# Sixteen weight loads moved from the SyncE queue to ScalarE's own queue

## The chip, the cores and the metric

The kernel runs on the 8 NeuronCores of one Trainium2 chip. Each core has its own program and its own engines (TensorE, VectorE, ScalarE, GpSimd, SyncE) and 16 DMA engines that move data between HBM and the core's SBUF; the cores don't exchange data. Two cores form a pair that computes one of four batch elements, each its own half of the query tokens. The metric is the device time of the slowest core, in microseconds (us); lower is better.

## What is computed

One block of a Perceiver-like model on x of 4 x 128 x 1024, with a context of 4 x 2048 x 1024, in single precision:

```
x = x + xattn(layernorm(x), mask, ctx, ctx, Wq, bq, Wk, bk, Wv, bv)
x = x + lightning_attn(layernorm(x), Wq, Wk, Wv, Wo, rms_w)
x = x + ffn(layernorm(x), w_gate, w_up, w_down, ln_weight)

xattn:  Q = x Wq' + bq;  the last 128 rows of keys and values are x Wk' + bk and x Wv' + bv,
        the other 1920 rows are ctx;  softmax(Q K' / 32 + mask) V
ffn:    h = silu(bit_linear(x, w_gate)) * bit_linear(x, w_up)
        out = bit_linear(rms_norm(h), w_down)
bit_linear(x, w): x rounded to 8 bits by row; w rounded to -1, 0, 1 with the scale 1 / mean(|w|) of the whole matrix
```

What matters here: a weight matrix of the FFN can be rounded only when all of it has been read, since its scale is a mean over the whole matrix.

## The kernel before

**Stages.** Per core: layer norm of the tokens and their transpose; the query projection with `Wq` (units `UQ`, 8 tiles); cross-attention over the context in four blocks (`KB`) of 512 keys (units `UC`, 15 tiles of 128 keys, with the new keys and values from units `UK` and `UV`, 8 tiles each); a second attention with its four 1024 x 1024 matrices (`wl`, 32 tiles); then the FFN: gate and up products, hidden row, down product. TensorE's program is one fixed order (from L965): keys 0, tokens, keys 1, `project(UQ)`, transposed query, keys 2 and 3, and then for each block b the function `scores(b)` (L930), half of the `UK` or `UV` projection (L902), and `block_values(b)`, which transposes the next block's keys (L908) and multiplies the values (L952) tile by tile.

**Ring loads.** Tiles of `wx`, `ctx` and `wl` are 128 x 1024 (512 KB, rows of 4 KB in a partition). They pass through a ring of 8 SBUF tiles (`ring`, L359), 4 in the later stages. The order of use and of load is the list `LOADS`, and before each reuse SyncE waits until TensorE has used the slot's last content (`unit_used`). Context tiles of a block stay in the ring from their transpose until their values are multiplied.

**FFN loads.** `w_gate`, `w_up` and `w_down` come as 16 tiles each, 128 x 2048 (1 MB, rows of 8 KB), named f = 0 to 15 (gate), 16 to 31 (up) and 32 to 47 (down), into `raw[f]` (L380). The gate tiles have SBUF room that nothing else uses before. Each is summed in absolute value when landed, by ScalarE (L445) or VectorE (L605); in block 2 of the attention the gate scale follows from the sums, ScalarE (L456) and VectorE (L644, L648) round the tiles in place, and up tiles are then loaded into the room that this frees (wait on `ternary`).

**Order of the loads.** All loads but two small ones are issued by SyncE in one program order, made by `dma_order`. The numbers in `GATE_BEFORE`, `UP_BEFORE` and `DOWN_BEFORE` say before which place of `LOADS` an FFN load goes out: gate loads at places 16 to 28, which is from `UC[4]` to `UV[0]`; up loads from place 39, right after the last `UV` tile; down loads at 67 and at the end. The mask blocks (`sc`, 256 KB each) go out behind `UC[3]`, `UC[7]` and `UC[11]`. ScalarE issues `decay` (`asb`, 512 KB) after the cross-attention and `lnw` later. ScalarE's program starts with `take_keys(0, 6)`, `take_tokens(0)` (copies to `keysT` and `xT`) and `take_keys(1, 0)`; then it waits for the query projection.

Of the kernel before, what the change touches and what calls it, by code (L numbers as in the profile page):

```python
# [2 lines left out]

# [64 lines left out]
GATE, UP, DOWN = 0, NG, 2 * NG  # L74
# [30 lines left out]
def dma_order():  # L105

    before = list(zip(GATE_BEFORE + UP_BEFORE + DOWN_BEFORE, FFN_ORDER))
    order = []
    for n in range(UNITS + 1):
        order += [("f", f) for b, f in before if b == n]  # L110
        order += [("a", k) for k in LOADS[n:n + 1]]
    return order


ORDER = dma_order()
MASK_AFTER = (UC[3], UC[3], UC[7], UC[11])

# [9 lines left out]
def build(nc, x_in, mask, ctx, wx, bqk, bv, wl, wf, lnw_in, rmsw, rot_cos, rot_sin, decay, ident_in, swap_in, out):  # L127
    es = ExitStack()
    with es:
        base = (nc.sbuf_base + 31) // 32 * 32  # L130

        def at(name, kib, shape, dt):
            return nc.alloc_sbuf_tensor_at(name, shape, dt, offset=base + int(kib * KIB))
# [5 lines left out]
        def f_room(f):  # L139
            m, n = divmod(f, NG)  # L140
            if m == 1 and n < FIRST_UP:
                return (188, 196, 144, 152)[n]
            if m < 2:
                return 8 * n
            return 8 * (n + FIRST_UP) if n < OVER_UP else (128, 136, 0, 8)[n - OVER_UP]

        raw = [at(f"ffn_raw{f}", f_room(f), [P, 2048], F32) for f in range(NF)]
# [92 lines left out]
        def sem(name):  # L240
            return es.enter_context(nc.semaphore(name))
# [12 lines left out]
        ffn_landed = [sem(f"ffn_landed{s}") for s in range(NG)]  # L254
# [173 lines left out]
        def _(act):  # L428
# [30 lines left out]
            def take_tokens(n):  # L459
                act.wait_ge(tx_done, 2 * n + 1)  # L460
                nc.scalar.copy(xT[:, 0:4, :].rearrange("p c t -> p (c t)"), ps[:, 4, :]).then_inc(xT_act, 1)

            def take_keys(t, b=4):

                cols = slice(t % BT * P, t % BT * P + P)
                act.wait_ge(keys_transposed, 2 * t + 1)
                if t < VT:
                    ins = nc.scalar.copy(keysT[:, 0:4, cols], ps[:, b, :].rearrange("p (c t) -> p c t", c=4))  # L468
                else:
                    for c in range(4):  # L470
                        ins = nc.scalar.activation(keysT[:, c, cols], ps[:, 4, c * P:(c + 1) * P], ACT.Identity,
                                                   bias=bias[:, EB + c:EB + c + 1])
                ins.then_inc(keysT_act, 1)


            take_keys(0, 6)
            take_tokens(0)
            take_keys(1, 0)
            act.wait_ge(unit_used, UQ[-1] + 1)
            nc.scalar.copy(stage[:, 0:512], ps[:, 2, :]).then_inc(q_act, 1)  # L480
# [700 lines left out]
```

## Time and profile before

| | |
|---|---|
| Time, median of 3 runs | 339.09 us (338.4 to 343.19) |
| Span of the profiled execution (slowest core, core 5) | 338.7 us |
| Spans of the cores | 328.4 to 338.7 us |
| TensorE busy | 265.2 us (78%) |
| TensorE weight loads | 127.0 us (37%), beside the matmuls |
| VectorE busy | 161.1 us (48%) |
| ScalarE busy | 171.8 us (51%) |
| GpSimd busy | 5.6 us (2%) |
| Read from HBM | 90.42 MB, 268 GB/s over the span |
| SyncE's queue (q1) | 90.13 MB |
| ScalarE's queue (q10) | 0.56 MB |

The profile is one execution, read on its slowest core. PE is TensorE, PEld its weight loads, DVE VectorE, ACT ScalarE, POOL GpSimd, SP SyncE; a name with q at its end (SPq, ACTq) is the engine's sequencer, which issues loads. L902 is line 902 of the kernel. Single-precision matmuls of 512 columns are recorded as two passes each, so a ring load in a projection shows as x4. A chain of waits goes back from the last instruction to what released it each time. Where DMA stands in it, the piece runs from the issue of a load to its landing.

### The profile page before, as it was taken

Reading aid. Unit: us, or ns where it says so; the run is one execution under the profiler, and the core shown is the slowest. Engines: PE = TensorE matmul, PEld = TensorE weight load, DVE = VectorE, ACT = ScalarE, POOL = GpSimd, SP = SyncE. Lnnn points to the kernel's source line nnn. Section 1 sums busy time; section 2 is a strip of 40 time slices with the busy share of each in tenths; the row PEclk is TensorE's granted clock in tenths of the full one; section 3 lists DMA queues with packets and bytes.
Section 4 is the critical chain, followed back from the end, with each engine's and each line's share of the span. In section 5 each row is a group of like instructions: output and inputs, shape, how many; then the busy total and the mean of one; then the engine's idle time right before and its main releaser. Section 6 shows DMA issues by size and latency. Waiting matters only on the chain.

```text
span 338.7 us, 2478 instructions; the slowest of 8 cores (328.4 to 338.7 us)
## 1 busy us (share of the span) xinstructions
PE 265.2 (78%) x880; PEld 127.0 (37%) x880; DVE 161.1 (48%) x212; ACT 171.8 (51%) x180; POOL 5.6 (2%) x16
## 2 busy tenths in 40 slices
PE   0898895999959999998669776678887497793554
PEld 0644443544434455443224222234373142351311
DVE  2202111154203647877910030048958917688895
ACT  1202064171515358954009994227599114888893
POOL 1000000000000000000000000000000001001000
PEclk9999986688868888888757779987977967699598
DMA  7969999999999855899997999983899999980001
GB/s 190 337 191 227 358 341 341 272 341 363 300 332 275 310 183 189 235 309 327 319 368 240 313 327 343 331 304 121 265 302 317 335 350 355 353 332 0 0 2 31
DMA packets 19196, 90.85 MB, mean 268 GB/s; under 512 B 2664, under 2 KB 2920, under 8 KB 13040
## 3 DMA queue, kind: packets, MB, share of 16 engines
q1 hardware_dynamic: 19024, 90.13, 81.0%
q10 hardware_dynamic: 160, 0.56, 0.5%
q8 instruction: 7, 0.11, 0.1%
q14 instruction: 5, 0.04, 0.0%
HBM read 90.42 MB, written 0.26 MB: 268 GB/s over the span
## 4 chain that ended last, share of the span: by engine, by line
PE 54%; DMA 23%; DVE 13%; issue 4%; ACT 3%; POOLq 0%; POOL 0%; SPq 0%; ACTq 0%; DVEq 0%
PE ps L902 25%; DMA ring<-wl 13%; DMA ring<-ctx 10%; PE ps L930 10%; PE ps L952 9%; PE ps L908 5%; DVE tern L648 3%; DVE w L644 2%; ACT junk L445 2%; PE ps L1050 1%; PE ps L891 1%; PE ps L1000 1%; PE ps L1024 1%; DVE absacc L605 1%; DVE hid L836 1%
## 5 line engine op out<-in xcount | busy, mean ns | idle before, releaser
L902 PE MATMUL ps<-ring,xT 128*128 128x512 f32 x192 | 102.5, 691 | 10.8 <-DMA ring<-wl 10.8
L445 ACT ACTIVATE junk<-ffn_raw 128x2048 fp8e4<-128x2048 f32 x37 | 70.7, 1910 | 33.2 <-DMA ffn_raw<-wf 31.5
L902 PEld LDWEIGHTS ps<-ring,xT 128*128 128x128 f32 x192 | 41.1, 220 | 69.3 <-issue 50.1
L456 ACT ACTIVATE w<-ffn_raw,wscale 128x2048 int16<-128x2048 f32 x33 | 63.7, 1996 | 4.7 <-DVE wscale L622 4.7
L648 DVE TENSOR_SCALAR tern<-w 128x2048 fp8e4<-128x2048 int16 (+1 forms) x48 | 48.5, 1045 | 4.7 <-ACT w L456 4.0
L952 PE MATMUL ps<-ring,pT 128*128 128x512 f32 x60 | 35.8, 736 | 1.5 <-DVE pT L722 1.5
L908 PE MATMUL ps<-ident,ring 128*128 128x128 f32 x120 | 21.2, 336 | 19.8 <-DMA ring<-ctx 17.9
L930 PE MATMUL ps<-keysT,qT 128*128 128x512 f32 x64 | 33.3, 681 | 0.9 <-DVE keysT L677 0.9
L468 ACT COPY keysT<-ps 128x512 f32<-128x512 f32 x15 | 8.8, 586 | 40.4 <-PE ps L908 40.4
L908 PEld LDWEIGHTS ps<-ident,ring 128*128 128x128 f32 x120 | 17.9, 174 | 27.5 <-issue 14.8
L677 DVE COPY keysT<-ps 128x512 f32<-128x512 f32 x15 | 10.3, 690 | 33.1 <-PE ps L908 33.1
L605 DVE TENSOR_REDUCE absacc<-ffn_raw 128x1 f32<-128x2048 f32 x11 | 24.8, 2279 | 2.6 <-DMA ffn_raw<-wf 2.5
L902 PE MATMUL ps<-ring,oT 128*128 128x512 f32 x32 | 18.9, 758 | 6.7 <-DMA ring<-wl 5.4
L930 PEld LDWEIGHTS ps<-keysT,qT 128*128 128x128 f32 x64 | 13.7, 216 | 19.1 <-issue 19.1
L644 DVE TENSOR_SCALAR w<-ffn_raw,wscale 128x2048 int16<-128x2048 f32 x14 | 17.9, 1280 | 0.0
L952 PEld LDWEIGHTS ps<-ring,pT 128*128 128x128 f32 x60 | 12.9, 236 | 12.9 <-issue 11.0
L1068 PE MATMUL ps<-tern,xqT 128*64 128x512 fp8e4 x128 | 15.9, 415 | 0.7 <-ACT xqT L559 0.7
L1097 PE MATMUL ps<-tern,hqT 128*64 128x512 bf16 x64 | 11.7, 491 | 5.0 <-DVE tern L648 4.1
L902 PEld LDWEIGHTS ps<-ring,oT 128*128 128x128 f32 x32 | 7.7, 248 | 17.3 <-issue 9.6
L767 DVE TENSOR_TENSOR rot<-ps,cosT 128x1024 f32<-128x1024 f32 (+1 forms) x2 | 2.4, 1215 | 21.8 <-PE ps L902 21.8
L495 ACT ACTIVATE sc<-sc,negmax 128x512 f32<-128x512 f32 x4 | 2.9, 718 | 16.0 <-DVE negmax L707 16.0
L1068 PEld LDWEIGHTS ps<-tern,xqT 128*64 128x64 bf16 x128 | 7.7, 120 | 8.5 <-issue 2.2
(133 smaller groups left out, 159.7 us busy)
## 6 DMA issues: line engine op xcount, KB each, us to landing
ffn_raw<-wf SPq DMA_DIRECT2D x48, 1024.0 KB, 14.2
ring<-wl SPq DMA_DIRECT2D x32, 512.0 KB, 9.2
ring<-wx SPq DMA_DIRECT2D x24, 512.0 KB, 10.5
ring<-ctx SPq DMA_DIRECT2D x15, 512.0 KB, 8.3
sc<-mask SPq DMA_DIRECT2D x4, 256.0 KB, 11.5
x<-x_in SPq DMA_DIRECT2D x1, 512.0 KB, 3.9
vnew<-bv SPq DMA_DIRECT2D x1, 512.0 KB, 5.5
asb<-decay ACTq DMA_DIRECT2D x1, 512.0 KB, 4.1
```

Source lines behind the costliest of these rows:

```text
L445: nc.scalar.activation(junk[:], raw[f][:], ACT.Abs, accum_out=absacc[:, f:f + 1], saturate=False).then_inc(abs_act, 1)
L456: nc.scalar.activation(w16[r], raw[r][:].rearrange("p (h c) -> p h c", h=2), ACT.Copy, scale=wscale[:, m:m + 1]).then_inc(round_act, 1)
L605: nc.vector.tensor_reduce(absacc[:, f:f + 1], raw[f][:], AX.X, ALU.add, apply_absolute_value=True).then_inc(abs_dve, 1)
L644: link(nc.vector.tensor_scalar(w16[r], raw[r][:].rearrange("p (h c) -> p h c", h=2), scale, 1.0, ALU.mult, ALU.min))
L648: nc.vector.tensor_scalar(tern[r][:, :, :], w16[r], -1.0, 1.0, ALU.max, ALU.min, **clamp).then_inc(ternary, 1)
L677: ins = nc.vector.tensor_copy(keysT[:, 4:8, cols], ps[:, b + 1, :].rearrange("p (c t) -> p c t", c=4))
L902: ins = nc.tensor.matmul(ps[:, b + h, :], lhs[:, c, :], ring[SLOT[units[c]]][:, 512 * h:512 * h + 512], start=(c == 0), stop=(c == EB - 1))
L908: ins = nc.tensor.transpose(ps[:, b + c // 4, (c % 4) * P:(c % 4 + 1) * P], src[:, c * P:(c + 1) * P], ident[:])
L930: ins = nc.tensor.matmul(ps[:, 6, :], qT[:, c, :], keysT[:, c, :], start=(c == 0), stop=(c == EB - 1))
L952: ins = nc.tensor.matmul(ps[:, 2 + h, :], pT[:, c, :], values[:, 512 * h:512 * h + 512], start=(c == 0), stop=(c == BT - 1))
L1068: ins = nc.tensor.matmul(ps[OWN * t:OWN * t + OWN, b + ic, :], xqT[:, c, :], tern[f][:, c % 2, 512 * t:512 * t + 512], start=(c == 0), sto ...
L1097: ins = nc.tensor.matmul(ps[OWN * h:OWN * h + OWN, 2, :], hqT[:, j, OWN * t:OWN * t + OWN], tern[f][:, ib % 2, 512 * h:512 * h + 512], sta ...
```

## The change

`dma_order` no longer puts gate loads (f below `UP` = 16) into SyncE's order. ScalarE issues all sixteen itself, in a row, after the copy of the first transposed tokens and ahead of `take_keys(1, 0)`. Source, target and semaphore of each load are the same as before; nothing else changes but six empty lines at the top, so line numbers after the change are smaller by 6.

```diff
@@ def dma_order():
     before = list(zip(GATE_BEFORE + UP_BEFORE + DOWN_BEFORE, FFN_ORDER))
     order = []
     for n in range(UNITS + 1):
-        order += [("f", f) for b, f in before if b == n]
+        order += [("f", f) for b, f in before if b == n and f >= UP]
         order += [("a", k) for k in LOADS[n:n + 1]]
     return order
@@ ScalarE's program
             take_keys(0, 6)
             take_tokens(0)
+            for f in range(GATE, UP):
+                act.dma_start(raw[f][:], wf[f]).then_inc(ffn_landed[f], 16)
             take_keys(1, 0)
             act.wait_ge(unit_used, UQ[-1] + 1)
             nc.scalar.copy(stage[:, 0:512], ps[:, 2, :]).then_inc(q_act, 1)
```

SyncE's order around the first gate loads, before, from the last two `UK` tiles of block 0 to the tiles `UC[4]` to `UC[7]` (`ffn_raw_49` is gate tile 0, `ring_193` to `ring_200` are the 8 ring tiles):

```order
L359 DMA ring_195<-wx 128x1024
L359 DMA ring_196<-wx 128x1024
L380 DMA ffn_raw_49<-wf 128x2048
L380 DMA ffn_raw_50<-wf 128x2048
L380 DMA ffn_raw_51<-wf 128x2048
L380 DMA ffn_raw_52<-wf 128x2048
L380 DMA ffn_raw_53<-wf 128x2048
L359 DMA ring_199<-ctx 128x1024
L380 DMA ffn_raw_54<-wf 128x2048
L359 DMA ring_200<-ctx 128x1024
L359 DMA ring_195<-ctx 128x1024
L359 DMA ring_196<-ctx 128x1024
```

The same place of SyncE's order after the change:

```order
L353 DMA ring_195<-wx 128x1024
L353 DMA ring_196<-wx 128x1024
L353 DMA ring_199<-ctx 128x1024
L353 DMA ring_200<-ctx 128x1024
L353 DMA ring_195<-ctx 128x1024
L353 DMA ring_196<-ctx 128x1024
L382 DMA sc<-mask 128x512
```

The `ctx` tiles now follow the `wx` tiles with nothing between. The same is so further on, where single gate loads stood between `UC[8]`, `UC[9]`, `UC[10]` and `UC[11]`.

ScalarE's start before (`keysT`, `xT` and `stage` are the copies named above):

```order
L468 COPY keysT<-ps 128x4x128
L461 COPY xT<-ps 128x512
L468 COPY keysT<-ps 128x4x128
L480 COPY stage<-ps 128x512
L484 ACTIVATE qT<-ps,bias 128x128 x4
```

ScalarE's start after the change (gate tiles 3 to 13 between, in a row):

```order
L462 COPY keysT<-ps 128x4x128
L455 COPY xT<-ps 128x512
L473 DMA ffn_raw_49<-wf 128x2048
L473 DMA ffn_raw_50<-wf 128x2048
L473 DMA ffn_raw_51<-wf 128x2048
...
L473 DMA ffn_raw_63<-wf 128x2048
L473 DMA ffn_raw_64<-wf 128x2048
L462 COPY keysT<-ps 128x4x128
L476 COPY stage<-ps 128x512
```

Sixteen issues stand between the copy of the first tokens and the copy of the second keys, with no wait among them.

## Rows read from the trace of the kernel before

**Rows 1.** The page's summary of the chain that ended last
```profile
PE 54%; DMA 23%; DVE 13%; issue 4%; ACT 3%; POOLq 0%; POOL 0%; SPq 0%; ACTq 0%; DVEq 0%
```

**Rows 2.** Stretch, length; busy us of five engines (instructions); clock, DMA share, GB/s
```profile
0.00:13.60 13.60, 3.84 (x17) 3.50 (x18) 3.38 (x7) 2.46 (x3) 1.18 (x8) 1.00 0.84 242
15.00:31.00 16.00, 15.56 (x34) 6.61 (x32) 1.10 (x2) 0.53 (x2) 0.00 (x0) 1.00 0.81 208
31.00:46.00 15.00, 12.58 (x45) 6.88 (x46) 4.23 (x10) 4.45 (x10) 0.00 (x0) 0.94 0.98 345
31.00:105.00 74.00, 62.93 (x180) 32.37 (x180) 18.45 (x27) 26.49 (x38) 0.00 (x0) 0.80 0.98 325
105.00:139.00 34.00, 33.71 (x99) 17.64 (x100) 20.62 (x26) 21.44 (x23) 0.00 (x0) 0.81 0.70 235
139.00:302.00 163.00, 128.71 (x422) 57.60 (x422) 86.75 (x102) 93.28 (x92) 2.78 (x6) 0.80 0.93 313
```

**Rows 3.** The chain in order of time: start us, us, what
```profile
15.35 15.22 PE ps L902 x32
...
46.08 10.73 DMA ring<-ctx
...
56.85 1.97 PE ps L908 x8
...
68.72 1.05 PE ps L908 x8
69.77 2.10 PE ps L952 x4
71.87 8.40 PE ps L930 x16
80.27 8.42 PE ps L902 x16
...
88.71 16.54 DMA ring<-ctx
...
108.66 8.40 PE ps L930 x16
...
125.73 0.53 PE ps L937 x4
```

**Rows 4.** SyncE's issues in order of time: start us, us, what
```profile
30.96 3.03 SPq L380 DMA_DIRECT2D ffn_raw<-wf  x5
46.08 0.33 SPq L359 DMA_DIRECT2D ring<-ctx  x1
...
266.39 3.57 SPq L380 DMA_DIRECT2D ffn_raw<-wf  x6
```

**Rows 5.** ScalarE in order of time: start us, us, what, idle before
```profile
11.77 0.59 ACT L461 COPY xT<-ps 128x512 f32<-128x512 f32 x1 [1.12 <-PE ps L891]
14.53 0.59 ACT L468 COPY keysT<-ps 128x512 f32<-128x512 f32 x1 [2.18 <-PE ps L908]
30.59 0.59 ACT L480 COPY stage<-ps 128x512 f32<-128x512 f32 x1 [15.47 <-PE ps L902]
```

**Rows 6.** Loads: issues, KB each, median us to landing; last the ring's three figures
```profile
ffn_raw<-wf SPq DMA_DIRECT2D x48, 1024.0 KB, 14.2
ring<-wl SPq DMA_DIRECT2D x32, 512.0 KB, 9.2
...
asb<-decay ACTq DMA_DIRECT2D x1, 512.0 KB, 4.1
...
DMA to landing us min/median/max: 3.4/9.5/22.2
```

**Rows 7.** Queues on core 6, 175.4 to 176.4 us: packets, MB, share of 16 engines
```profile
DMA packets 44, 0.23 MB, mean 229 GB/s; under 512 B 8, under 2 KB 8, under 8 KB 24
...
q1 hardware_dynamic: 28, 0.16, 55.2%
q10 hardware_dynamic: 16, 0.07, 43.4%
```

## The prediction

> **What bounds the kernel now.** First the summary of the chain that ended last [rows 1]: TensorE has 54% of the span and DMA 23%, and the DMA part is waits for `ring` tiles, from `wl` and from `ctx`. The TensorE part is single-precision matmuls that follow each other, so nearly all of the chain is "multiply a ring tile, or wait for one". Then the table by stage [rows 2]. From 31 to 105 us the 16 DMA engines have no pause (share 0.98) and move 325 GB/s. From 105 to 139 us they are busy at 0.70 (235 GB/s) while TensorE has no pause: attention is bound by TensorE there. From 139 to 302 us DMA is at 0.93 again. From 15 to 31 us DMA moves only 208 GB/s, because a ring tile can be loaded only once its slot is used up: this is the one early stretch with spare bandwidth.
>
> The chain in order of time [rows 3] says where a ring load comes too late. `UC[4]` is issued at 46.08 us and its keys start at 56.85; `UC[11]` is issued at 88.71 and its keys start at 105.29. The order of issue [rows 4] says why: five gate loads (5 MB) went into the SyncE queue at 30.96 us, and the other eleven stand between the later ring loads. One queue is served in order, so a ring load pays for each gate megabyte ahead of it. At 345 GB/s a gate load is 3.0 us and a ring load 1.5 us.
>
> **The change part by part.** Sixteen issues leave SyncE and go to ScalarE behind its copy of `xT`, which ends at 12.4 us [rows 5]. All their targets are free at the start, so there is no wait among them. A gate issue takes 3.03 us / 5 = 0.6 us [rows 4], so ScalarE is kept for 16 x 0.6 = 9.7 us, to 22.1 us. Behind them stands the copy of the second keys, at 14.53 us before [rows 5]. TensorE asks for it only after the query projection, whose result is taken at 30.59 us, so 8 us of cover remain: cost 0. Without that cover the issues would cost 22.1 - 14.5 = 7.6 us. On SyncE sixteen issues go away, and the engine only waits less; gain 0 by itself. The sums of the gate tiles (ScalarE and VectorE) get their data no later, since all 16 MB land sooner: 0.
>
> What counts is how 16.8 MB on ScalarE's queue and the ring loads on SyncE's share the same engines from about 13.6 us on (12.4 us, and 1.2 us for an issue to turn into packets, an estimate from a ring load's smallest landing of 3.4 us [rows 6] less its 1.5 us of data and a tail). The only place in this trace where both queues have work is the `decay` load. It landed in 4.1 us, where the `wl` tiles take 9.2 and FFN loads 14.2 [rows 6]: a queue does not stand behind the other's backlog. How it shares is to be read from one microsecond in which both have work [rows 7]: on core 6 SyncE's queue, with FFN rows of 8 KB, moves 0.16 MB in 28 packets, ScalarE's, with rows of 4 KB, 0.07 MB in 16 (both counts hold marks of a few bytes too). That is 2.3 to 1 in bytes, which fits turns by packet better than by byte. After the change it is the gate, 8 KB a row, against ring tiles, 4 KB a row, and by packets a ring load would get one third. From both sides: one third by packets, one half by bytes. I take one third, the nearer to core 6's 0.07 of 0.23 MB.
>
> [...]
>
> Now the sum. SyncE's queue up to `UC[7]` holds x 0.52, the identity 0.07, 20 ring loads of 0.524 and two mask blocks of 0.26 MB: 11.6 MB. Of these 242 GB/s x 13.6 us = 3.3 MB have gone at 13.6 us [rows 2], 8.3 MB are left. At one third, 8.3 MB let 16.6 MB of gate pass, so all of the gate goes ahead of `UC[7]`: 25.1 MB. For the rate I take 335 GB/s, between the 345 of 31 to 46 us and the 325 of 31 to 105 us [rows 2]. 25.1 / 335 = 75 us, so `UC[7]` is there at 88.5 us, with 1 us to land 89.5. Its keys and the last values are 1.05 + 2.10 us [rows 3]: block 0 ends at 92.6 us, against 71.87 before. On the way the query projection starves too: about 4.7 of its eight loads are still to come at 13.6 us, at 335 / 3 = 112 GB/s they take 4.7 us each, and `UQ[7]` lands near 36 us, where TensorE before took a load every 15.22 / 8 = 1.9 us [rows 3] and was through at 30.6.
>
> From there a gain comes back. The gate is through, so ring loads are alone: 8.40 + 8.42 + 0.53 us and four times 1.05 + 2.10 us = 29.95 us without a wait, where 108.66 - 71.87 = 36.8 us passed before. Block 2 starts at 122.5 us instead of 108.66: 13.9 us late. After the long wait of before the first keys took 1.97 us instead of 1.05 [rows 3]; about 1 us of that kind comes on top. Nothing later takes it back: the `up` loads stand behind the last `UV` load in the SyncE queue, and from there DMA is at 0.93 to the end of loading [rows 2]. Sum +15 us. The profiled span is 338.7 us, 0.4 below the median of 339.09; I put the +15 on the median: 354 us.
>
> **The rivals.**
> (a) Half and half by bytes; this one ends on the other side. A ring load takes 3.1 us at 168 GB/s. `UQ[7]` lands at 13.6 + (1.4 + 1.05) / 0.168 = 28.2 us, when it is needed; `UK[3]` lands at 50.6 us (6.2 MB), when TensorE gets to it; `UC[4]` goes out at 46 to 48 us and lands 5 us later, before 54.9. Block 0 ends near 70 us, `UC[11]` lands near 95 us, before TensorE gets to it, and block 2 starts at 100 us: 8 to 9 us early, 331 us. For it: the two pieces of waiting in the chain, 10.73 and 16.54 us [rows 3], would both be gone. Against it: core 6. The point where it turns: 29.95 us of work must end by 108.66, so block 0 must end by 78.7; 8.3 MB in 13.6 to 74.5 us is 136 GB/s, a share of 0.41.
> (b) No change: a share near 0.41 to 0.45, so that the early loss and the later gain cancel; 339 to 342 us. [...]
> (c) ScalarE is held at its issues because its queue takes only so much. Six gate loads on top of ring loads went out at 0.6 us each at 266.39 us [rows 4], so at least 6 MB fit. If no more did, the other 10.8 MB would have to drain first, at 223 GB/s 48 us, and the second keys would be copied at 64 us. TensorE needs them where the query result is taken, at 31.2 us before, and from there to the end of block 0 it took 40.7 us: block 0 would end near 105 us, 12 us later than in my sum, 366 us.
> (d) Two queues at once move less: core 6's stretch shows 229 GB/s in all [rows 7]. At 300 GB/s in place of 335 block 0 ends 9 us later, 363 us.
>
> **How the numbers follow.** Packets with the gate ahead (354, from 348 to 360): 0.50. (d): 0.08. (c): 0.06. (b): 0.18. (a): 0.18. A change of under 2% (6.8 us) can hardly be told from none. Faster by over 2%: (a), 0.18. Within: (b) and a little of the first, 0.20. Slower: 0.62. The range goes from 331 (leaving half of (a)) to 366 (leaving what (c) and (d) have above). The likeliest case alone is 348 to 360.
>
> **What the changed profile would show.** The ACTq row shows 16 issues from 12.4 us with the next copy near 22 us; if they stretch over tens of us it is (c). TensorE waits for `ring` from `wx` between 17 and 45 us, which it does nowhere before; if it doesn't, it is (a). The gate is landed by about 90 us on q10 with twice q1's bytes. The keys of `UC[4]` come near 75 us and block 0 ends near 92. The wait of 16.5 us for `UC[11]` is gone. DMA from 92 to 150 us is far from full. The stage from `wl` on keeps its length. The prediction is wrong if q1 gets 0.41 or more, or if the later stage makes up what the early one lost.

## The result and the profile after

| | before | after |
|---|---|---|
| Median of all executions, timed side by side | 339.83 us | 361.19 us |
| Ratio after / before, undisturbed executions | 1 | 1.0428 (95% interval 1.0359 to 1.0496) |
| Profiled execution | span 338.7 us | 356.74 us, span 354.9 us on core 4 |
| Mean span of the 8 cores | 333.6 us | 348.3 us |
| TensorE busy | 265.2 us (78%) | 268.4 us (76%) |
| SyncE's queue, ScalarE's queue | 90.13, 0.56 MB | 73.35, 17.34 MB |

The change makes the kernel 4.3% slower. On the 339.09 us of before that is 353.6 us (351.3 to 355.9); the prediction said 354. Two of the four executions of after (366.59 and 365.64 us, beside 356.74 and 354.7) were disturbed on one die and are not in the ratio. The changed kernel was timed once more beside the last two experiments below:

> The changed kernel once more, timed beside the next two. Every theory: about 354 us, some 4 to 5% over the kernel before; block 0's softmax ends near 99 us, block 2 starts near 126 us.

It came to 355.18 us against 343.55, ratio 1.035 (1.0288 to 1.0413), with block 0's softmax ended at 98.68 us and block 2 begun at 125.57 on core 1; the ratio is below the 4 to 5% that were expected.

The page of after: the summary of the chain that ended last, for [rows 1], and the loads, for [rows 6].

```profile
PE 50%; DMA 32%; DVE 11%; ACT 3%; issue 3%; POOLq 0%; POOL 0%; SPq 0%; ACTq 0%; DVEq 0%
...
ffn_raw<-wf SPq DMA_DIRECT2D x32, 1024.0 KB, 12.8
ffn_raw<-wf ACTq DMA_DIRECT2D x16, 1024.0 KB, 38.8
```

DMA's part of the chain grew from 23 to 32%. The table by stage of after (columns as in [rows 2], stages cut where block 0 ends, and blocks 2 and 3 begin):

```profile
15.00:31.00 16.00, 12.25 (x28) 5.23 (x26) 0.69 (x1) 0.00 (x0) 0.00 (x0) 1.00 1.01 336
31.00:46.00 15.00, 5.60 (x8) 1.86 (x8) 0.69 (x1) 0.32 (x1) 0.00 (x0) 0.73 0.99 334
46.00:92.00 46.00, 32.14 (x84) 16.16 (x84) 6.11 (x12) 12.85 (x20) 0.00 (x0) 0.75 0.99 323
92.00:126.00 34.00, 31.94 (x109) 16.97 (x110) 12.74 (x15) 16.18 (x21) 0.00 (x0) 0.95 0.50 164
126.00:151.40 25.40, 25.17 (x88) 13.25 (x87) 19.06 (x25) 18.88 (x22) 0.00 (x0) 1.00 0.52 170
151.40:318.00 166.60, 135.96 (x423) 61.48 (x423) 88.81 (x104) 95.59 (x96) 2.78 (x6) 0.74 0.94 310
```

The slack of 15 to 31 us is filled (336 against 208 GB/s), and the same bandwidth stands idle later: 164 and 170 GB/s from 92 to 151 us. The gate bytes now go ahead of ring tiles that TensorE needs sooner. The chain of after in order of time, with the first matmuls of each block's scores (L926, before L930):

```profile
18.43 12.83 DMA ring<-wx
...
34.95 38.48 DMA ring<-wx
...
77.29 14.83 DMA ring<-ctx
...
92.16 1.56 PE ps L904 x8
93.72 2.94 PE ps L948 x4
96.66 0.87 PE ps L904 x8
97.53 1.72 PE ps L948 x4
99.25 6.87 PE ps L926 x16
...
126.15 6.88 PE ps L926 x16
...
151.41 7.40 PE ps L926 x16
```

A ring tile now needs 12.8, 38.5 and 14.8 us where the chain stands on it. The account, against [rows 3] and, for block 3, its row `138.90 8.40 PE ps L930 x16` in the same view of before: block 0 ends at 99.25 us instead of 71.87 (+27.4), block 2 begins at 126.15 instead of 108.66 (+17.5), block 3 at 151.41 instead of 138.90 (+12.5), and the end comes 16.2 us later (354.9 and 338.7). So 27.4 us were lost, 9.9 came back in block 1, 5.0 in block 2, and 3.7 went again behind. These are two cores, the slowest of each kernel. In the mean over the eight cores, taken at the first scores matmul of the next block, block 0 ends at 97.06 us (94.7 to 99.1 by core) instead of 69.82 (68.9 to 71.7), block 2 begins 17.8 us later, block 3 12.6, and the end comes 14.7 us later. Where a difference of a few us matters below, these means are given.

Why tiles are late is in the counts of both queues from 20 to 60 us:

```profile
DMA packets 2594, 13.21 MB, mean 330 GB/s; under 512 B 422, under 2 KB 422, under 8 KB 1416
...
q10 hardware_dynamic: 1331, 9.64, 70.8%
q1 hardware_dynamic: 1262, 3.56, 28.4%
```

The packets are nearly one to one, the bytes 2.7 to 1. By the sizes in the trace, ScalarE's queue has 1177 packets of 8 KB there, and SyncE's 738 of 4 KB (`ring`), 256 of 2 KB (two mask blocks) and 128 of 64 bytes (`bias`): each is one row. The other 294 are marks of 4 bytes. The shorter rows are why the ring's queue gets 0.27 of the bytes and not a third: with 4 KB in each of its 1122 rows it would have 4.60 of 14.24 MB, 0.32.

Such counts alone would fit turns of a whole load as well as turns of a row, since every large load here has 128 rows. The load of `bias` tells them apart: its 128 rows of 64 bytes take 11 ns each at most. From 31.8 to 34.5 us, where most of SyncE's packets are such rows:

```profile
q10 hardware_dynamic: 111, 0.80, 87.0%
q1 hardware_dynamic: 109, 0.09, 10.9%
```

Behind 118 of the 128 rows a packet of ScalarE's queue begins 6 to 8 ns after the row's start (core 4; at random moments of that stretch one does so in 11%), and the rows stretch over 6.9 us. In turns of a whole load a row of `bias` would mostly be followed by the next one. So one turn is one row, down to 64 bytes. The longer rows took turns in the same way: behind 251 of the 256 mask rows, and behind 1364 of the 1386 `ring` rows of 20 to 85 us, a packet of ScalarE's queue begins 3 to 5 ns before the row's recorded end (at random moments one does so in 9%).

ScalarE did not get away from its issues as planned either, which its rows in order of time show:

```profile
12.12 33.52 ACTq L473 DMA_DIRECT2D ffn_raw<-wf  x16
45.68 0.58 ACT L462 COPY keysT<-ps 128x512 f32<-128x512 f32 x1 [32.98 <-issue]
46.16 0.59 ACT L476 COPY stage<-ps 128x512 f32<-128x512 f32 x1
```

Sixteen issues took 33.52 us, not 9.7. Issue by issue, nine took 0.39 to 0.65 us each and the others, from 17.3 us on, 3.3 to 5.1 us each. What TensorE waited for, from 15 to 126 us (total, times, longest):

```profile
PE ps L898 <- DMA ring<-wx: 12.4, 6, 4.3
PE ps L904 <- ACT stage L476: 9.3, 1, 9.3
PE ps L904 <- DMA ring<-ctx: 3.7, 2, 2.0
```

The middle row is the price of ScalarE's stop, if the ring would not have taken those 9.3 us anyhow. That was the first question for the experiments.

### The profile page after: what moved, and what is told of

It is laid out like the page before. It is cut to its first block, busy times and chain, and to the rows that moved or that the text cites. A ratio compares the mean times of both kernels' runs of the same rounds, so it can differ in the third digit from the quotient of the medians.

```text
span 354.9 us, 2478 instructions; the slowest of 8 cores (343.5 to 354.9 us)
## 1 busy us (share of the span) xinstructions
PE 268.4 (76%) x880; PEld 127.8 (36%) x880; DVE 160.7 (45%) x212; ACT 172.0 (48%) x180; POOL 5.6 (2%) x16
## 3 DMA queue, kind: packets, MB, share of 16 engines
q1 hardware_dynamic: 16720, 73.35, 63.3%
q10 hardware_dynamic: 2464, 17.34, 14.5%
## 4 chain that ended last, share of the span: by engine, by line
PE 50%; DMA 32%; DVE 11%; ACT 3%; issue 3%; POOLq 0%; POOL 0%; SPq 0%; ACTq 0%; DVEq 0%
PE ps L898 21%; DMA ring<-wx 14%; DMA ring<-wl 11%; PE ps L948 8%; DMA ring<-ctx 6%; PE ps L926 6%; PE ps L1064 4%; PE ps L904 4%; DVE tern L644 3%; DVE w L640 2%; PE ps L1020 1%; PE ps L1046 1%; ACT w L450 1%; PE ps L1029 1%; PE ps L887 1%
## 5 line engine op out<-in xcount | busy, mean ns | idle before, releaser
L898 PE MATMUL ps<-ring,xT 128*128 128x512 f32 x192 | 107.6, 717 | 22.5 <-DMA ring<-wx 12.4
L898 PEld LDWEIGHTS ps<-ring,xT 128*128 128x128 f32 x192 | 42.0, 227 | 84.1 <-issue 49.1
L904 PE MATMUL ps<-ident,ring 128*128 128x128 f32 x120 | 19.8, 320 | 16.5 <-DMA ring<-ctx 13.0
L948 PE MATMUL ps<-ring,pT 128*128 128x512 f32 x60 | 30.7, 643 | 1.8 <-DVE pT L718 1.8
L926 PE MATMUL ps<-keysT,qT 128*128 128x512 f32 x64 | 30.8, 637 | 0.9 <-DVE keysT L673 0.9
L904 PEld LDWEIGHTS ps<-ident,ring 128*128 128x128 f32 x120 | 16.7, 165 | 22.8 <-issue 17.2
L898 PE MATMUL ps<-ring,oT 128*128 128x512 f32 x32 | 20.0, 796 | 4.1 <-DMA ring<-wl 2.9
L926 PEld LDWEIGHTS ps<-keysT,qT 128*128 128x128 f32 x64 | 13.0, 205 | 17.6 <-issue 17.5
L1064 PE MATMUL ps<-tern,xqT 128*64 128x512 fp8e4 x128 | 17.5, 445 | 0.7 <-ACT xqT L555 0.7
L1093 PE MATMUL ps<-tern,hqT 128*64 128x512 bf16 x64 | 13.0, 544 | 4.7 <-DVE tern L644 3.8
L948 PEld LDWEIGHTS ps<-ring,pT 128*128 128x128 f32 x60 | 11.3, 206 | 11.9 <-issue 9.3
## 6 DMA issues: line engine op xcount, KB each, us to landing
ffn_raw<-wf SPq DMA_DIRECT2D x32, 1024.0 KB, 12.8
```

The lines of the kernel that those rows point to most:

```text
L898: ins = nc.tensor.matmul(ps[:, b + h, :], lhs[:, c, :], ring[SLOT[units[c]]][:, 512 * h:512 * h + 512], start=(c == 0), stop=(c == EB - 1))
L904: ins = nc.tensor.transpose(ps[:, b + c // 4, (c % 4) * P:(c % 4 + 1) * P], src[:, c * P:(c + 1) * P], ident[:])
L926: ins = nc.tensor.matmul(ps[:, 6, :], qT[:, c, :], keysT[:, c, :], start=(c == 0), stop=(c == EB - 1))
L948: ins = nc.tensor.matmul(ps[:, 2 + h, :], pT[:, c, :], values[:, 512 * h:512 * h + 512], start=(c == 0), stop=(c == BT - 1))
L1064: ins = nc.tensor.matmul(ps[OWN * t:OWN * t + OWN, b + ic, :], xqT[:, c, :], tern[f][:, c % 2, 512 * t:512 * t + 512], start=(c == 0), sto ...
L1093: ins = nc.tensor.matmul(ps[OWN * h:OWN * h + OWN, 2, :], hqT[:, j, OWN * t:OWN * t + OWN], tern[f][:, ib % 2, 512 * h:512 * h + 512], sta ...
```

## The experiments

Two theories stood at the start. Theory S (share): the ring's packets take turns with the gate's, gate packets are twice as long, and the ring load is what TensorE waits for; ScalarE's stop hides behind it. Theory H (hold): ScalarE's stop is a large part of the loss. Rivals of S were that the early bytes cost so much because two queues work at once, or that it is the bytes themselves, whatever their queue. Every variant computes the same output. Times of block starts are those of the first scores matmuls in the chain of waits, on the profile's slowest core, unless another core is named.

**Half of the gate at the old place, half later.** ScalarE issues eight gate loads where the change has sixteen, and eight behind `take_keys(3)`.

```diff
-            for f in range(GATE, UP):
-                act.dma_start(raw[f][:], wf[f]).then_inc(ffn_landed[f], 16)
+            load_gate(0, 8)
             take_keys(1, 0)
@@
             take_keys(3)
+            load_gate(8, 16)
```

> Sixteen gate loads on ScalarE's queue as in the changed kernel, but eight at its place and eight only behind the copies of keys 2 and 3 (near 53 us in the trace after), so that ScalarE should not be held at its issues while TensorE waits for the copy of the query result. Theory S (ring loads get one third of the bytes, and the ring loads set the end of block 0): the wait of 9.3 us for ScalarE's copy goes, but TensorE then waits as long for UK and UC tiles; the gate queue is never empty for long, block 0 ends within 3 us of 99 us, total 352 to 356 us, ratio to before 1.035 to 1.05. Theory H (the held ScalarE is what costs): block 0 ends 9 us earlier, near 90 us, total 345 us, ratio 1.016.

Measured: 353.72 us, before on the same chip 339.47, ratio 1.031 (1.0207 to 1.0413). ScalarE's queue:

```profile
11.47 4.48 ACTq L472 DMA_DIRECT2D ffn_raw<-wf  x8
...
51.03 4.63 ACTq L472 DMA_DIRECT2D ffn_raw<-wf  x8
```

Eight loads go out without a stop, and TensorE waits for no ScalarE copy. Still block 0 ends at 91.89 us on core 0 and block 2 begins at 118.78. The first eight loads were through near 51 us, and until the next ones took effect the ring had the engines nearly to itself: from 51 to 55 us q1 moved 1.21 MB and q10 0.15. Block 0 ends 7.4 us earlier than in after on the slowest cores, and 4.5 in the mean (92.56 against 97.06). This could be the hold or the gap; the run with ten loads first, below, tells them apart.

**Rows of 4 KB instead of 8 KB.** The same two groups, each gate load cut into two loads of 1024 columns, so that its rows are as long as the ring's.

```diff
+                    for h in range(2):
+                        act.dma_start(raw[f][:, 1024 * h:1024 * h + 1024], wf[f][:, 1024 * h:1024 * h + 1024])
```

> As x1, but each gate tile is loaded as two loads of half its columns, so that gate rows have 4 KB like ring rows (32 issues instead of 16). Same bytes, same queue, same places. Theory S (engines take turns by row packet): the two queues get equal bytes, about 165 GB/s each where both have work, in place of 110 and 225; ring loads keep up, block 0 ends at 68 to 74 us, block 2 starts near 98 us, total 328 to 333 us, ratio 0.97. If the share is not set by the row size (turns by load, or a fixed preference for one queue), q1 keeps one third and the total is that of x1.

Measured: 364.5 us (360.32 to 369.05), about 7% over the 339.47 of before. The expectation missed, since the sixteen half loads were held just as sixteen whole ones were:

```profile
10.26 25.34 ACTq L473 DMA_DIRECT2D ffn_raw<-wf  x16
...
42.62 38.95 ACTq L473 DMA_DIRECT2D ffn_raw<-wf  x16
```

Again nine went out quickly, now with half the bytes, 4.7 MB instead of 9.4. The limit is one of loads (or their rows), not of bytes. ScalarE, held until 81.6 us, came late with the exponential of block 0, and TensorE waited 24.4 us for it. The run is no test of theory H for the changed kernel, but it shows what a hold costs once no wait for the ring covers it. It does test the share: from 35 to 50 us, with gate and ring rows of one length, both queues moved nearly the same.

```profile
DMA packets 1350, 4.43 MB, mean 295 GB/s; under 512 B 144, under 2 KB 144, under 8 KB 1349
...
q10 hardware_dynamic: 672, 2.45, 54.3%
q1 hardware_dynamic: 677, 1.96, 43.4%
```

Packets are 1 to 1 again, and bytes go as row lengths do; SyncE's share is the smaller since 256 of its 677 packets are 2 KB rows of the mask and 350 are rows of 4 KB, where ScalarE's queue has 599 of 4 KB. These half loads halve the bytes of a load too, so that turns by load, which the expectation set against turns by row, would have given the same; the rows of `bias` above decide that. The total fell to 295 GB/s, from 334 with 8 KB rows in after's stretch of 31 to 46 us.

**All gate loads early in SyncE's queue.** The kernel before, with one line changed; there is only one queue.

```diff
-GATE_BEFORE = [16, 16, 16, 16, 16, 17, 20, 20, 20, 24, 24, 25, 26, 27, 28, 28]
+GATE_BEFORE = [8] * NG
```

> The kernel before with all sixteen gate loads in SyncE's own queue, in a row ahead of UQ[6]: the early place alone, without the second queue. Theory S says that the early place is the harm and that the second queue softens it: 18.7 MB are then ahead of UQ[6] at 12 us, which lands near 68 us; the query projection ends near 72 us, block 0 near 106, block 2 starts near 133, total 360 to 364 us, ratio 1.065. If the second queue were the harm (two queues share badly, or move less together), this kernel would be as fast as before or at least faster than the changed one, under 350 us.

Measured: 374.65 us, ratio 1.1097 (1.0943 to 1.1251). SyncE's issues and TensorE's largest wait:

```profile
7.34 33.06 SPq L380 DMA_DIRECT2D ffn_raw<-wf  x16
```

```profile
PE ps L902 <- DMA ring<-wx: 43.7, 1, 43.7
```

So a second queue is better than none for the same early bytes, 4% instead of 11%, though they go out some 5 us earlier here: a part of the engines is more than nothing. SyncE is stopped at its issues too (33.06 us for sixteen; from the eighth on all but one took 2.3 to 8.2 us), so the stop is no property of ScalarE.

**Paced by ScalarE.** The gate loads in four groups: five behind keys 3, four behind the exponential of block 0, two behind keys 7, five behind the exponential of block 1; near the places of before, on the second queue.

```diff
             take_keys(3)
+            load_gate(0, 5)
@@ behind the exponential of block b
+                if b < 2:
+                    load_gate((5, 11)[b], (9, 16)[b])
@@ behind keys 7
+                    if b == 0:
+                        load_gate(9, 11)
```

> The second queue alone, without the early place: ScalarE issues the gate loads near the times at which SyncE did before: five behind the copy of keys 3 (36 us), four behind the exponential of block 0 (52), two behind keys 7 (70), five behind the exponential of block 1 (88). Theory S: ring loads don't stand behind gate loads any more (10.73 us for UC[4], 16.54 us for UC[11] in the chain before), each takes 5 to 6 us; most of the waits between 46 and 105 us go, block 2 starts at 99 to 103 us instead of 108.66, total 330 to 335 us, ratio 0.975 to 0.985. If a third of the bytes is too little for the ring here too, TensorE waits for UC[5] to UC[7] near 60 us instead, and the total is 339 us or more.

Measured: 349.12 us, ratio 1.0295 (1.0222 to 1.0367); the gain missed. Block 0 ends at 71.33 us on core 7, and at 71.25 in the mean, 1.4 later than before. But the last group waits for an exponential and lands at 118.7, and block 2, from 108.57, stands on it:

```profile
92.74 25.95 DMA ffn_raw<-wf
118.71 2.30 DVE absacc L608
...
121.78 9.82 PE ps L905 x16
```

The gate's own deadline, the scale needed in block 2, had not been among the costs in the expectation: a gate load can be too late as well as too early. ScalarE, which sums the tiles in program order, also waited for tiles ahead of its copies of keys, and TensorE 4.6 us with it.

**Ten at the old place, six later.** As the first experiment, with 10 and 6: no full hold, and no gap between the groups.

> The changed kernel with ten gate loads at its place and six behind the copies of keys 2 and 3. In the trace after the first nine issues took 0.4 to 0.65 us and the tenth 4 us, so ScalarE should be through with ten by about 21 us, and the gate queue should not run empty before the last six come near 50 us (with eight it was empty for some 3 us, in which the ring loads got 0.9 MB). Theory S (ring loads at a third of the bytes set the end of block 0, the held ScalarE is hidden behind them): block 0 ends within 2 us of the changed kernel's 99 us and the total is 353 to 357 us, ratio 1.04 to 1.05. Theory H (the 9.3 us wait for ScalarE's copy costs): block 0 ends near 91 us, total 346 to 349 us, ratio 1.02 to 1.03.

Measured: 355.75 us (355.37 to 356.69), before on that chip 343.66, about 3.5% over it, as the changed kernel's 1.035 and 1.043.

```profile
10.48 10.12 ACTq L472 DMA_DIRECT2D ffn_raw<-wf  x10
...
51.40 3.93 ACTq L472 DMA_DIRECT2D ffn_raw<-wf  x6
```

ScalarE is free at 20.6 us instead of 45.7. Block 0 ends at 97.08 us on core 4 instead of 99.25, but in the mean over the cores at 97.50 against 97.06, and against 97.72 in the changed kernel timed again. So the stop is worth nothing that can be told from the spread of the cores; TensorE's waits for `ring` from `wx` grew to 17.8 us, from 12.4, in place of the 9.3 for the stage. Theory S holds: the stop is hidden behind the starved ring. That leaves the gap for the 4.5 us of the first experiment; no run has the gap alone.

**Small groups with 4 KB rows, and with 8 KB rows.** Two kernels with the same points of issue in seven small groups (from 10 to 100 us, 4 MB first, no group over eight loads), one with half loads of 4 KB rows, one with whole loads. The diff to the paced kernel, whose groups behind keys 3 and 7 are gone, for the first (its numbers count half loads):

```diff
+            load_gate(0, 8)
             take_keys(1, 0)
@@ behind the copy of the stage
+            load_gate(8, 14)
@@ behind the exponentials of blocks 0 and 1
-                    load_gate((5, 11)[b], (9, 16)[b])
+                    load_gate((14, 26)[b], (20, 32)[b])
@@ behind keys 4, 5 and 6
+                        if b == 0 and j < 3:
+                            load_gate(20 + 2 * j, 22 + 2 * j)
```

> One of a pair with x7. Gate tiles from ScalarE's queue in five batches (four tiles at the changed kernel's place, three behind the copy of the query result, three behind the exponential of block 0, one behind each of keys 4 to 6, three behind the exponential of block 1), each tile as two loads with rows of 4 KB; never more than ten loads are outstanding, so ScalarE is not held. Theory S: while both queues have work ring loads get half of the bytes, about 155 GB/s; block 0 ends at 68 to 73 us, block 2 starts at 102 to 107 us, total 333 to 339 us, ratio 0.98 to 1.0.

> The other one of the pair: the same batches at the same places, each tile as one load with rows of 8 KB as in the changed kernel. Theory S: ring loads get one third, about 110 GB/s, while both queues have work; block 0 ends 4 to 8 us later than in x6 (75 to 80 us), block 2 starts at 106 to 112 us, total 339 to 345 us, ratio 1.0 to 1.02. If the row size does not matter for the share, x6 and x7 are equal within 1%.

Measured: 348.54 us with 4 KB rows, 351.19 (343.32 to 353.5) with 8 KB, before 343.66: about 1.4% over it for the first, while the second scatters too widely for a comparison. Neither gained, and with 4 KB rows block 0 did not end at 68 to 73 us either. It ends at 79.08 us (core 1) with 4 KB rows and 83.27 (core 6) with 8 KB, in the mean over the cores at 79.35 and 81.44: the difference has the forecast sign, but is 2.1 us where 4 to 8 were expected. In the 4 KB kernel the late gate stands in the chain again:

```profile
100.59 21.68 DMA ffn_raw<-wf
122.30 2.30 DVE absacc L611
```

**One queue, gate loads in the ring's gaps.** The kernel before, with three of the first five gate loads moved up into the stretch of 15 to 31 us, where [rows 2] show 208 GB/s.

```diff
-GATE_BEFORE = [16, 16, 16, 16, 16, 17, 20, 20, 20, 24, 24, 25, 26, 27, 28, 28]
+GATE_BEFORE = [9, 12, 14, 16, 16, 17, 20, 20, 20, 24, 24, 25, 26, 27, 28, 28]
```

> No second queue: the kernel before with three of its sixteen gate loads moved forward in SyncE's own queue, one ahead of UQ[7], one ahead of UK[0], one ahead of UK[2] (issued near 19, 25 and 28 us instead of 31 us), where DMA had spare bandwidth (208 GB/s from 15 to 31 us). If the waits between 46 and 105 us come from too much backlog in one queue, 2 to 3 MB less of it at 46 us lets UC[4] land near 50 us, before it is needed: block 0 ends at 66 to 68 us instead of 71.9, block 2 starts at 100 to 103, total 329 to 333 us, ratio 0.97 to 0.98, faster than both kernels. If early gate loads hurt the ring in any queue, the query projection waits and the total is 340 us or more.

Measured: 341.93 us (338.11 to 342.66) against 343.66, 0.995, which is no change; a gain of 2 to 3% was expected. Block 0 ends at 68.2 us on core 0, but in the mean only 1.4 us earlier than before (68.46 against 69.82), and block 2 begins at 108.1, in the mean 0.5 later. From 15 to 126 us TensorE waits 15.9 us for context tiles in five pieces:

```profile
PE ps L908 <- DMA ring<-ctx: 15.9, 5, 6.1
PE ps L902 <- DMA ring<-wx: 3.3, 2, 2.3
```

Moving three loads earlier doesn't take them from ahead of `UC[11]`. Up to there the same bytes have to come, so the wait only changes its place.

**The stop alone.** The kernel before, all loads in SyncE's queue; ScalarE waits ahead of its second copy of keys until `UK[3]` has landed.

```diff
             take_tokens(0)
+            wait_unit(act, UK[3])
             take_keys(1, 0)
```

> The kernel before, all loads in SyncE's queue in their old order, but ScalarE waits, ahead of its copies of the first keys, for keys that come only near 35 to 40 us. This is the stop of ScalarE alone, without a second queue. Theory 'the ring's share sets it': the copies of keysT and the stage end 8 to 12 us later than before (27 to 31 us there), TensorE waits about as long ahead of its transposes, the ring stays ahead meanwhile, and block 0's softmax, which waits for keys 4 to 7 until 71.9 us anyhow, ends 0 to 5 us later; total 339 to 345 us, ratio 1.00 to 1.015. Theory 'the stop of ScalarE is the cost': block 0 ends 15 us or more later and the total is 350 us or more.

Measured: 349.76 us against 343.55, ratio 1.012 (1.0043 to 1.0197). ScalarE on core 3:

```profile
37.32 0.59 ACT L468 COPY keysT<-ps 128x512 f32<-128x512 f32 x1 [25.30 <-DMA ring<-wx]
37.80 0.59 ACT L481 COPY stage<-ps 128x512 f32<-128x512 f32 x1
```

The stage is copied 7.2 us later than in [rows 5], and TensorE waits 10.8 us for it. Block 0 ends at 75.74 us on this core, and in the mean over the cores 4.9 us later than before (74.73 against 69.82). A stop of this length with a fed ring costs 1.2% by itself. In after the stage is copied another 8.4 us later, yet there the stop costs nothing that can be told, since the ring is late anyhow.

**One queue, five gate loads behind `UC[11]`.** The gaps again, and the last five gate loads behind the keys of block 1.

```diff
+GATE_BEFORE = [9, 12, 14, 16, 16, 17, 20, 20, 20, 24, 24, 28, 28, 28, 28, 28]
```

> The kernel before, with each gate load still in SyncE's queue but more of them behind the keys of block 0 and the last five behind those of block 1. Theory 'bytes ahead of each key': block 0's softmax ends near 68 us (71.9 before), the wait for keys 8 to 11 (5 us in the variant with the same first eleven places) goes, block 2 starts at 100 to 103 us, then some of the gain is lost where the mean's matmuls wait for the last gate tiles (near 113 us); total 333 to 337 us, ratio 0.98 to 0.995. Rival: TensorE slows by its clock once it has fewer waits, and block 2 starts at 106 us or later; ratio 0.995 to 1.005.

Measured: 342.98 us against 343.55, ratio 0.9998 (0.9954 to 1.0041). Block 0 ends only 0.6 us earlier in the mean (69.26), where 68 was expected. Then the expected gain comes: the keys of block 1 wait 1.76 us for their tile, where the chain of before has 16.54 us of a load, and block 2's scores begin at 101.52 us (core 1), in the mean at 101.72, which is 4.5 us earlier than before. Then TensorE stands before the mean's matmuls:

```profile
PE ps L908 <- DMA ring<-ctx: 5.9, 2, 4.2
PE ps L962 <- DVE tot L615: 5.4, 1, 5.4
```

The last gate tile lands at 112.8 us, and block 3 begins at 139.86 on that core, in the mean at 136.50 against 136.61: all of the gain is gone, and the time is that of before. The wait is not all of it. Behind it TensorE's clock was lower on this core, 0.65 where before had 0.81, and from the mean's matmuls to the next keys it took 11.8 us instead of 9.2:

```profile
115.40:126.70 11.30, 11.25 (x20) 5.06 (x21) 4.30 (x8) 4.79 (x5) 0.00 (x0) 0.65 0.39 132
```

So the expectation's rival, a slower clock, has a part in it. Two deadlines share one stream of bytes, `UC[11]` for its keys and the last gate tile for the mean, and in these kernels its order moved the waiting between them and did not remove it. No version faster than before was found; that none exists is not shown.

## Why the prediction was right, and where its steps were off

- **The ring load gets one third, by packets: right.** 1331 against 1262 packets, and 2.7 to 1 in bytes (a share of 0.27 from 20 to 60 us, 0.31 from 20 to 90, where mask and `bias` rows are 429 of 2234 packets instead of 384 of 1262). With 4 KB rows it is 672 against 677 packets, bytes 1.25 to 1. The turns measured on `bias` are of one row (118 of 128), so a packet here is a row.
- **Rival (b)**, no change, needed a share of 0.41 to 0.45 for the ring; it had 0.27 to 0.31. The loads of the two issuers interleave (1331 and 1262 packets from 20 to 60 us), and that changed who waits, by 4.3%, and against one queue in nearly the same early place by 6 to 7% the other way.
- **The query projection is starved until about 36 us: right.** Its last tile's matmuls start at 35.68 us.
- **ScalarE's issues keep it for 9.7 us: wrong, and that it cost nothing was luck.** "A gate issue takes 3.03 us / 5 = 0.6 us" took the six issues of [rows 4] for a rate, and (c) rested on the claim that at least 6 MB fit. The issues took 33.52 us. (c)'s mechanism occurred, with the second keys copied at 45.68 us and not at 64; nine loads went out at once, not six. TensorE did wait 9.3 us for the copy, past the 8 us of cover, but the ring was so late that the wait cost nothing in the end: with ten loads first block 0 ends as late (97.50 against 97.06 us in the mean). With a fed ring the stop alone moved it by 4.9 us.
- **Keys of `UC[4]` near 75 us, block 0's end at 92.6: late by 6.7 us.** The rate was mis-sized a little (327 GB/s from 20 to 90 us against the 335 taken). Its 1.2 us from issue to packets and 1 us to land were estimates: on ScalarE's queue the first packet came at 16.08 us, 3.96 us after the first issue (core 4), and a landing apart from its data is shown in no run. The keys of `UC[4]` came at 82.77 us: TensorE was behind, since the last two `UK` tiles came late, at 73.48 and 78.54 us, and took 3.8 us each where a tile took 1.9 to 2.1, at a granted clock of 0.50:

```profile
73.40:82.30 8.90, 7.54 (x9) 2.77 (x10) 0.00 (x0) 0.00 (x0) 0.00 (x0) 0.50 1.00 339
```

  The sum lets a ring load go out whatever TensorE does; but `UC[6]` could be issued only at 77.29 us, when `UK[2]` was used up, and landed 14.83 us later. And the step "Its keys and the last values are 1.05 + 2.10 us" failed: `UC[6]` was waited for until 92.16 us, and two tiles' work was still to do, 1.56 + 2.94 + 0.87 + 1.72 = 7.1 us, in part again at a lowered clock (0.61 from 93.7 to 96.7 us; 2.94 against 1.72 us for the same four matmuls).
- **Block 1 in 29.95 us and 1 more: off by 4.1 us the other way.** It took 26.90 us. The waits were gone as said, but the matmuls were faster, below. Block 2 then saved another 5.0 us that no step had.
- **The stage from `wl` on keeps its length: nearly.** From block 3 to the end it took 203.5 us against 199.8, at a granted clock of 0.73 against 0.81 over that stretch, and TensorE was busy 156.4 us in it instead of 147.8.
- **The sum.** 27.4 - 9.9 - 5.0 + 3.7 = 16.2 us on the slowest cores, 14.7 in the mean over the cores; +15 was predicted as 20.7 - 6.8 + 1. The mechanism was right, and the errors in its terms, +6.7, -9.0 and +3.7, nearly cancelled. That 353.6 us lies so close to 354 is luck.
- **Rival (a)** needed a share of 0.41 for the ring; it had 0.27 to 0.31. Whether half would have brought its 8 us was not tried in this form, but the two kernels with gate loads in the gaps speak against it: in them what the ring gained was lost again before block 2 or block 3. **Rival (d)** fell for 8 KB rows (334 GB/s), and its mechanism appeared for 4 KB rows (295).

## What to carry to other kernels

In these runs a second queue was not free bandwidth but a claim on turns, and its weight was the length of its rows: bulk loads with rows twice as long took two thirds of the engines' time or more from the critical queue (70.8% from 20 to 60 us, and 2.7 to 1 in bytes; with gate and ring rows of one length 1.25 to 1), until the bulk was through. Before moving bulk loads earlier, write down the deadline of each transfer and the bytes that must precede it; where the engines are full up to the deadline, reordering moved the wait and no more in the kernels tried here. And an engine that computes should not issue more loads in a row than its queue takes at once (nine here), for it stands still for the others (33.52 us for sixteen, 4.48 for eight).

## What was not expected of the hardware

**A queue took about nine loads, then its issuer stopped.** From an empty queue nine 1 MB loads or nine 512 KB loads go out at 0.4 to 0.9 us each on ScalarE's queue, and each of the next ones of that group takes 1.8 to 5.1 us; SyncE's queue stopped in the same way, from the eighth gate load on (2.3 to 8.2 us for all but one). Sixteen took 33.52 us for 1 MB and 25.34 us for 512 KB. Whether loads or their 128 rows are counted was not tried.

**TensorE's clock gave back 8 us.** That is an estimate: 29.95 - 26.90 = 3.1 us in block 1, and 30.24 - 25.26 = 5.0 us in block 2, from its start to block 3's. TensorE in blocks 1 and 2, before and after, on the slowest cores: matmuls by line and shape of 72 to 125 us before, and of 99 to 152 us after.

```profile
L930 PE MATMUL ps<-keysT,qT 128*128 128x512 f32 x32 | 17.2, 699 | 0.0
L902 PE MATMUL ps<-ring,xT 128*128 128x512 f32 x31 | 16.7, 702 | 0.0
```

```profile
L926 PE MATMUL ps<-keysT,qT 128*128 128x512 f32 x34 | 15.1, 592 | 0.0
L898 PE MATMUL ps<-ring,xT 128*128 128x512 f32 x32 | 14.1, 595 | 0.0
```

And the stretch of 99 to 152 us of after by windows:

```profile
99.00:126.00 27.00, 25.10 (x86) 12.82 (x85) 11.36 (x13) 13.73 (x19) 0.00 (x0) 1.00 0.52 171
126.00:152.00 26.00, 25.77 (x89) 13.48 (x88) 19.66 (x26) 19.48 (x22) 0.00 (x0) 1.00 0.54 173
```

The granted clock is 1.00 on all eight cores for these 53 us, where all eight had 0.81 from 105 to 139 us before; the sixteen matmuls of a block's scores take 6.87 us instead of 8.40, in the ratio of the clocks. In the 46 us up to 92 us TensorE had been busy for 32.14, where before it was busy for 62.93 of 74 [rows 2]. The changed kernel timed again, and the kernels that hold back 8 or 6 gate loads, show 1.00 from 100 to 140 us on all eight cores too. The one with all gate loads early in SyncE's queue is mixed, 0.81 on cores 0 and 1 and 1.00 on the other six from 111 to 143 us. TensorE's own load does not tell the two apart: it was busy for 50.87 of the 53 us at 1.00 on each of the eight cores, and for 33.43 to 34.00 of the 34 us at 0.81. From block 3 on the clock was 0.73 against 0.81, and part of the gift went back. What decides between 1.00 and 0.81 was not tried, and the gain is not one to count on.
